# A decoder layer on one core: V's bias moved into the output projection's, the mask on TensorE in the last group, three buffers for self-attention's probabilities

**Profiler page.** The page is one execution under the profiler, slowest core; times in us unless marked ns, Lnnn a source line. Parts: engine busy times, 40 slices in busy tenths (PEclk is TensorE's granted clock), DMA queues, the critical chain, the costliest instruction groups (busy, mean ns, idle before and its releaser), DMA issues.

```text
span 399.0 us, 7582 instructions
## 1 busy us (share of the span) xinstructions
PE 336.9 (84%) x2661; PEld 240.7 (60%) x2661; DVE 263.7 (66%) x942; ACT 154.5 (39%) x301; POOL 113.2 (28%) x203
## 2 busy tenths in 40 slices
...
DMA packets 26702, 42.58 MB, mean 107 GB/s; under 512 B 8153, under 2 KB 18529, under 8 KB 24361
## 3 DMA queue, kind: packets, MB, share of 16 engines
...
...
## 4 chain that ended last, share of the span: by engine, by line
PE 64%; DVE 20%; DMA 5%; issue 4%; ACT 2%; POOL 2%; SPq 2%; POOLq 0%; DVEq 0%; ACTq 0%
DVE x L777 8%; PE bank_a L877 7%; PE bank_a L879 6%; PE bank_a L878 6%; PE bank_a L956 4%; PE bank_a L926 4%; PE bank_b L1021 4%; PE bank_b L1010 4%; PE bank_a L943 3%; PE bank_b L1013 3%; PE bank_b L1011 3%; DVE nma L713 3%; PE bank_b L1056 2%; PE bank_b L1057 2%; PE bank_b L998 2%
## 5 line engine op out<-in xcount | busy, mean ns | idle before, releaser
L777 DVE CUSTOM_DVE_ANT_0 x<-bank_b,mraw 128x128 f32<-128x128 f32 x256 | 59.0, 286 | 8.6 <-PE bank_b L998 2.5
L595 ACT ACTIVATE pb<-bank_b 128x512 f32<-128x512 f32 x64 | 37.6, 600 | 59.7 <-PE bank_b L1013 42.5
L587 ACT ACTIVATE pa<-bank_a 128x512 f32<-128x512 f32 x64 | 37.5, 597 | 25.6 <-PE bank_a L943 13.5
L713 DVE TENSOR_REDUCE nma<-bank_a 128x4 f32<-128x512 f32 x64 | 39.9, 681 | 6.4 <-PE bank_a L926 6.2
L877 PE MATMUL bank_a<-xH,wH 128*128 128x256 f32 x128 | 37.2, 290 | 3.4 <-DVE xL L685 3.4
L1010 PE MATMUL bank_b<-idr,mH 128*128 128x512 f32 x64 | 36.2, 566 | 0.6 <-DVE nmb L777 0.5
L878 PE MATMUL bank_a<-xL,wH 128*128 128x256 f32 x128 | 36.5, 286 | 0.0
L879 PE MATMUL bank_a<-xH,wL 128*128 128x256 f32 x128 | 36.5, 285 | 0.0
L998 PE MATMUL bank_b<-kx,qx 96*128 96x128 bf16 x256 | 26.9, 252 | 11.0 <-DVE nmb L777 8.2
L926 PE MATMUL bank_a<-ks,qs 96*128 96x128 bf16 x256 | 25.2, 250 | 10.6 <-DMA ks<-scr_k 8.4
L998 PEld LDWEIGHTS bank_b<-kx,qx 96*128 96x128 bf16 x256 | 18.4, 112 | 20.4 <-DVE nmb L777 12.4
...
## 6 DMA issues: line engine op xcount, KB each, us to landing
...
```

Source lines behind the costliest of these rows:

```text
L713: dve.tensor_reduce(nma[:, b, 4 * j:4 * j + 4], pa_bank(i, *step)[:].rearrange("p (m t) -> p m t", m=KT), AX.X, ALU.max, negate=True).then ...
L777: last = dve.tensor_tensor_reduce(x2[:, b, r * P:(r + 1) * P], pb_bank(i, *step)[:, r * P:(r + 1) * P], mraw[:], -1.0, -LOWEST, ALU.add, A ...
```

**Starting point.**

| what | before |
|---|---|
| time, median of 3 runs | 401.22 us (400.49 to 401.77) |
| the profiled execution | 400.77 us |
| its span | 399.0 us |
| granted TensorE clock, mean of the span | 0.881 |
| TensorE busy | 336.9 us (84%) |
| VectorE busy | 263.7 us (66%) |
| ScalarE busy | 154.5 us (39%) |
| GpSimd busy | 113.2 us (28%) |
| four score matmuls of cross-attention's `s` step (L998), in the chain at 346.21 us | 0.44 us |
| TensorE busy in 120 to 180 us | 59.97 of 60 us |
| VectorE, V's bias added (line 707) | 5.5 us, x8, 687 ns |
| VectorE, residual added to the output projection, permuted (line 738) | 8.9 us, x8, 1118 ns |
| TensorE's longest waits | 8.4 us at the start (L1064 for line 843), 8.4 us for the stacked keys (L926), 8.7 us in four waits for the routing (L1042), 8.2 us in eleven waits for the masked maxima (L998) |

**Computes.**

```python
def _L0_attn_ref(x, attn_qkvw, attn_qkvb, attn_ow, attn_ob):
    qkv = x @ attn_qkvw + attn_qkvb
    ...
    scores = jnp.einsum('bhqd,bhkd->bhqk', q, k) * scale
    probs = jax.nn.softmax(scores, axis=-1)
    ctx = jnp.einsum('bhqk,bhkd->bhqd', probs, v)
    ctx = jnp.transpose(ctx, (0, 2, 1, 3)).reshape(B, S, H)
    return ctx @ attn_ow + attn_ob
...
def _L0_xattn_ref(q, k, v, start_pos, mask):
    scores = jnp.einsum('bsgrd,btgd->bgrst', xq, xk) / math.sqrt(HEAD_DIM)
    scores = scores + mask
    probs = jax.nn.softmax(scores.astype(jnp.float32), axis=-1).astype(q.dtype)
    out = jnp.einsum('bgrst,btgd->bsgrd', probs, xv)
...
def _L0_ffn_ref(x, weight, bias, gate_w, in_channel_scale, out_channel_scale):
    routing = jax.nn.softmax(router_logits.astype(jnp.float32), axis=1).astype(x.dtype)
    in_scale = routing @ in_channel_scale
    out_scale = routing @ out_channel_scale
    out = xf * in_scale @ ste_sign(weight).T * out_scale + bias
...
x = _layernorm(x + _L0_attn_ref(x, ...), axis=-1)
x = _layernorm(x + _L0_xattn_ref(x, ctx_1024, ctx_1024, 0, mask_SxS2_ff0), axis=-1)
x = _layernorm(x + _L0_ffn_ref(x, ...), axis=-1)
```

**Patch.** It changes these things:
- `pa` has three buffers in place of two.
- V's bias is no longer added to V. Since every row of probabilities sums to one, the bias times the output weights is added to the output bias once (new step `C0.vb`, 12 matmuls). V is then only copied, on ScalarE.
- The output weights' columns are permuted as they are split, so that the projection comes out in the order of `x1`, and the add behind it is not permuted.
- In the last group (`MASKED`) the mask is added in cross-attention's `s` step by two matmuls, and one VectorE reduction takes the four maxima. In the other groups the elementwise output that nobody reads is bf16, in two alternating halves.
- The rows of the maxima are copied by one transfer in place of three.
- ORDER is another one.

```diff
--- before.py
+++ after.py
@@ -31,11 +31,12 @@
...
 VW = 32
-NP = 2
+NP = 3
 NPB = 4
...
 QBLK = 3 * H
+MASKED = NG - 1
@@ -48,53 +49,53 @@
...
-    A0.lc C0.small C0.w:0 A0.xt:0 A0.xt:1 C0.w:1 C0.w:2 B0.cp:0 B0.cp:1 A1.lc A0.xb A0.q:0 C0.sign A0.q:1 A0.q:2
-    A0.ldq:0 A0.q:3 A0.ldk:0 A0.ldq:1 A0.ldk:1 B0.ctx:0 A0.v:1 C0.mask C0.scales A0.v:0 B0.ctx:1 C0.ow A0.s:0,0 A0.s:0,1
...
-    B2.pv:1,0 B2.cx:0 B2.st:1,5 B2.st:1,6 B2.st:1,7 A3.ct:0 B2.ot:1,0 B2.pv:1,1 B3.cp:1 B2.rl:0 B2.ot:1,1 A3.st:1,2
-    B2.rt:0 A3.op:0 A3.st:1,3 A3.pv:1,1 A3.st:1,4 A3.pv:1,2 A3.pv:1,3 A3.st:1,5 A3.st:1,6 A3.pv:1,4 A3.st:1,7 A3.pv:1,5
-    A3.pv:1,6 B2.rr:0 A3.pv:1,7 A3.n1:0 B2.n2:1 B2.is:0 B2.os:0 A3.ot:1,0 A3.ot:1,1 B3.ctx:1 B3.xt:0 B2.cx:1 A3.ct:1
...
+    C0.small C0.w:0 A0.xt:0 A0.xt:1 A0.lc B0.cp:0 B0.cp:1 A1.lc C0.w:1 C0.w:2 A0.q:0 A0.q:1 A0.ldq:0 A0.q:2 A0.q:3 C0.ow
+    A0.v:0 A0.v:1 C0.scales C0.sign C0.swt:3 A0.ldk:0 C0.swt:0 A0.ldk:1 A0.ldq:1 C0.mask C0.vb A0.xb A0.s:0,0 A0.s:0,1
+    A0.s:0,2 A0.s:0,3 A0.s:0,4 A0.s:0,5 A0.s:0,6 A0.s:0,7 C0.swt:1 C0.swt:2 A0.mt:0 C0.rows A0.s:1,0 A0.s:1,1 A0.s:1,2
...
+    A3.st:0,3 A3.pv:0,0 A3.pv:0,1 B2.s:1,4 A3.mt:1 A3.st:0,4 A3.st:0,5 A3.pv:0,2 A3.pv:0,3 B2.s:1,5 B2.s:1,6 B2.pv:0,1
+    B3.cp:0 B2.s:1,7 B2.ot:0,0 A3.st:0,6 A3.pv:0,4 A3.st:0,7 A3.st:1,0 A3.pv:0,5 A3.pv:0,6 A3.pv:0,7 A3.st:1,1 A3.st:1,2
+    B2.mt:1 B3.ctx:0 B3.ldc:0 A3.st:1,3 B2.ot:0,1 A3.ot:0,0 A3.pv:1,0 A3.ot:0,1 A3.pv:1,1 A3.pv:1,2 B2.st:1,0 B2.st:1,1
+    B2.st:1,2 B2.st:1,3 B2.st:1,4 B2.pv:1,0 B2.st:1,5 B2.st:1,6 B2.st:1,7 B2.n2:0 B2.cx:0 A3.ct:0 B2.pv:1,1 B2.ot:1,0
+    A3.pv:1,3 B2.ot:1,1 A3.op:0 A3.st:1,4 B2.rl:0 A3.st:1,5 B2.rt:0 A3.pv:1,4 A3.st:1,6 A3.st:1,7 B3.cp:1 A3.pv:1,5
...
@@ -303,6 +306,9 @@
...
+        def by_dim(ap):
+            return ap.rearrange("p (m d h) -> p m d h", m=KT, d=HD)
+
         def tile_permuted(ap):
@@ -348,13 +354,13 @@
...
             sp.dma_start(graw[:], gate_w).then_inc(ld_small, 16)
+            sp.dma_start(vraw[:], qkvb[2 * H:3 * H].rearrange("(t p) -> t p", p=P)).then_inc(ld_small, 16)
             sp.dma_start(wraw[:, :, H:2 * H], wv[:, :, H:2 * H]).then_inc(ld_w[1], 16)
             sp.dma_start(wraw[:, :, 2 * H:3 * H], wv[:, :, 2 * H:3 * H]).then_inc(ld_w[2], 16)
-            sp.dma_start(vbias[:], qkvb[2 * H:3 * H].partition_broadcast(P)).then_inc(ld_vb, 16)
+            sp.dma_start(obias[:], ob.partition_broadcast(P)).then_inc(ld_ob, 16)
             load_c(0)
...
             sp.dma_start(fraw[:], fw.rearrange("(ot p) n -> p ot n", p=P)).then_inc(ld_fw, 16)
-            sp.dma_start(obias[:], ob.partition_broadcast(P)).then_inc(ld_ob, 16)
             sp.dma_start(mraw[:], mask).then_inc(ld_mask, 16)
@@ -414,10 +420,8 @@
...
                     ring.wait_emptied(sp, i, "mt", b)
-                    for c in range(NPART):
-                        row = dst[SR + c:SR + c + 1, b]
-                        sp.dma_start(row.rearrange("r h m t -> r (h m) t"),
-                                     src[c * HEADS:(c + 1) * HEADS, b, :]).then_inc(done, 16)
+
+                    sp.dma_start(dst[SR:SM, b].rearrange("r h m t -> r (h m) t"), src[:, b, :]).then_inc(done, 16)
                 elif thread == "A" and name == "lc":
@@ -487,12 +491,13 @@
                 if thread == "A" and name == "xb":
                     pool.wait_ge(x_loaded, 16 * (i + 1))
                     if i == 0:
-                        pool.wait_ge(ld_ob, 16)
+                        rb.wait_emptied(pool, 0, "vb")
                     else:
 
                         ra.wait_emptied(pool, i - 1, "op", 1)
                     for b in range(GB):
-                        pool.tensor_tensor(xb[:, b, :], x_in[:, b, :], obias[:], ALU.add).then_inc(xb_made, 1)
+                        pool.tensor_tensor(by_dim(xb[:, b, :]), by_head(x_in[:, b, :]).rearrange("p m h d -> p m d h"),
+                                           by_head(obias[:]).rearrange("p m h d -> p m d h"), ALU.add).then_inc(xb_made, 1)
                 elif thread == "A" and name == "q":
                     j = step[1]
                     part, slot = (qp[:, 0], j) if j < 2 else (kp[:, 2], j - 2)
@@ -547,7 +552,8 @@
                 elif thread == "C" and name == "ow":
...
                     for kt in range(KT):
-                        pool.tensor_tensor(owL[:, kt, :], oraw[:, kt, :], owH[:, kt, :].bitcast(F32), ALU.subtract).then_inc(ow_low, 1)
+                        pool.tensor_tensor(by_dim(owL[:, kt, :]), by_head(oraw[:, kt, :]).rearrange("p m h d -> p m d h"),
+                                           by_dim(owH[:, kt, :].bitcast(F32)), ALU.subtract).then_inc(ow_low, 1)
@@ -576,6 +582,13 @@
...
                     last.then_inc(a_first, 1)
+                elif thread == "A" and name == "v":
+                    b = step[1]
+                    ra.wait_full(act, i, *step)
+                    if i == 0:
+                        act.wait_ge(ones_a, 1)
+                    act.activation(va[:, b].rearrange("p (h m) w -> p m h w", m=KT)[:, :, :, 0:HD],
+                                   pa_bank(i, *step)[:].rearrange("p (m h d) -> p m h d", m=KT, d=HD), ACT.Copy).then_inc(*ra.is_empty(i, *step))
                 elif name == "st":
@@ -656,7 +669,7 @@
                 elif thread == "C" and name == "ow":
...
                     for kt in range(KT):
-                        act.activation(owH[:, kt, :], oraw[:, kt, :], ACT.Copy).then_inc(ow_high, 1)
+                        act.activation(by_dim(owH[:, kt, :]), by_head(oraw[:, kt, :]).rearrange("p m h d -> p m d h"), ACT.Copy).then_inc(ow_high, 1)
                 elif thread == "C" and name == "sign":
@@ -698,15 +711,6 @@
...
                     dve.tensor_copy(parts[:, 1, :, 2 * slot:2 * slot + 2, :], wide_a[:, j % 2].rearrange("p (m b t) -> p b m t", m=2, b=GB)).then_inc(a_second, 1)
-                elif thread == "A" and name == "v":
-                    b = step[1]
-                    ra.wait_full(dve, i, *step)
-                    if i == 0:
-                        dve.wait_ge(ld_vb, 16)
-                        dve.wait_ge(ones_a, 1)
-                    dve.tensor_tensor(va[:, b].rearrange("p (h m) w -> p m h w", m=KT)[:, :, :, 0:HD],
-                                      pa_bank(i, *step)[:].rearrange("p (m h d) -> p m h d", m=KT, d=HD),
-                                      vbias[:].rearrange("p (m h d) -> p m h d", m=KT, d=HD), ALU.add).then_inc(*ra.is_empty(i, *step))
                 elif thread == "A" and name == "s":
@@ -735,7 +739,7 @@
...
                     dve.wait_ge(xb_made, n + 1)
-                    dve.tensor_tensor(tile_permuted(x1[:, b, :]), by_head(pa_bank(i, *step)[:]), by_head(xb[:, b, :]), ALU.add).then_inc(*ra.is_empty(i, *step))
+                    dve.tensor_tensor(x1[:, b, :], pa_bank(i, *step)[:], xb[:, b, :], ALU.add).then_inc(*ra.is_empty(i, *step))
                     ra.wait_emptied(dve, i, *step)
@@ -766,15 +770,23 @@
                 elif thread == "B" and name == "s":
...
                     rb.wait_full(dve, i, *step)
-
-                    if g > 0:
-                        rb.wait_emptied(dve, i, "s", b, g - 1)
+                    if i >= MASKED:
+                        dve.tensor_reduce(nmb[:, b, :].rearrange("p (h k) -> p h k", k=KT)[:, 4 * (g % 2):4 * (g % 2) + 4, g // 2],
+                                          pb_bank(i, *step)[:].rearrange("p (r t) -> p r t", r=4), AX.X, ALU.max,
+                                          negate=True).then_inc(*rb.is_empty(i, *step))
+                        continue
+
+
+                    unread = x2[:, b, :].bitcast(BF16)
+                    if g > 1:
+                        rb.wait_emptied(dve, i, "s", b, g - 2)
                     elif i > 0:
...
                         col = (4 * (g % 2) + r) * KT + g // 2
-                        last = dve.tensor_tensor_reduce(x2[:, b, r * P:(r + 1) * P], pb_bank(i, *step)[:, r * P:(r + 1) * P], mraw[:], -1.0, -LOWEST,
+                        part = 4 * (g % 2) + r
+                        last = dve.tensor_tensor_reduce(unread[:, part * P:(part + 1) * P], pb_bank(i, *step)[:, r * P:(r + 1) * P], mraw[:], -1.0, -LOWEST,
                                                         ALU.add, ALU.min, nmb[:, b, col:col + 1])
...
                 elif thread == "B" and name == "ot":
@@ -782,6 +794,8 @@
...
                     rd = rdb[:, 16 * u:16 * u + 16].rearrange("p (r c o) -> p r c o", r=4, o=1)
+                    if u == 0 and i >= MASKED:
+                        dve.wait_ge(out_stored[b], 16 * i)
                     dve.reciprocal(rd, v[:, :, :, HD:HD + 1]).then_inc(recip_b[b], 1)
@@ -839,10 +853,10 @@
...
                 elif thread == "C" and name == "small":
-                    dve.wait_ge(ld_small, 32)
+                    dve.wait_ge(ld_small, 48)
                     dve.tensor_copy(bperm[:].rearrange("p (d h) -> p d h", d=HD), permuted(braw[:])).then_inc(bias_permuted, 1)
                     rb.wait_full(dve, 0, "small")
```

(67 more changed lines are left out.)

23 lines of the change are left out of this document (14 added, 9 removed).

**Effect.** The edit saved 4.5% of the run time.

The changed kernel takes 383.02 us (median of 4, 379.96 to 385.03) against 400.86 us before (median of 4, 399.99 to 401.77): 17.8 us less, a ratio of 0.9548 with a 95% interval of 0.9469 to 0.9627.

A forecast was written before the change was run, and what follows sets the result against it. TensorE was taken to be full and set the pace over most of the span, VectorE only in the last group. Savings of 3.7, about 2 and about 2 us made 7.7 us off 401.2: 393.5 us, between 387 and 400.

The forecast's parts named there:

- relief of VectorE and ScalarE: Middle stages: V's bias and permuted add off VectorE, third probability buffer; about 2 us by shorter gaps and fewer clock drops.
- the place of one load: Before the last group's scores: the new order issues the first sequence's context-key load long before; part of about 2 us less.
- the mask on TensorE: Last group's scores: sixteen sets fall from 17.3 us to 13.6 us, 3.7 us less.
- earlier loads and the single transfer: Last group: first context-key load issued long before, maxima's rows in one transfer instead of three; about 2 us less.
- The cost of a set: Last group's scores, TensorE time per set: about 1.30 us at half clock, 0.70 at full, mean about 0.85.
- TensorE was fuller, as said: Last group's scores: TensorE fuller than before, so the full clock for most of it; granted clock before was 0.62.
- The start: Kernel start: the folded bias's twelve matmuls fall into TensorE's wait for the stacked keys; nothing either way.
- The strongest way to the other side: Last group's scores stay at half clock, 3.5 us more; folded bias delays first scores; ends at 403.7 us; slower: chance 0.09.
- The wait at the start that it named: Kernel start, in the slower case: the folded bias holds the first scores until the output weights are split, some 3 us.

**Why the prediction was right on the side and wrong on the size.**

The prediction was 393.5 us (387 to 400), 7.7 us less than before; measured were 383.0 us, 17.8 us less.

**The main cause, which it missed: the middle of the kernel.** The prediction held that TensorE is full there, that relief of VectorE and ScalarE is therefore worth little, and put it at about 2 us by shorter gaps and fewer clock drops. The middle (from the second residual add of the first group, called the first cut, to that of the last group) went from 234.0 to 217.9 us, 16.1 us. That term was mis-sized by a factor of eight, though it named the mechanism: for the same matmuls TensorE's busy time in the middle fell by 12.3 us, from 219.8 to 207.4 us, as the granted clock rose from 0.93 to 0.99, and its idle time fell by 3.8 us, from 14.3 to 10.5 us. "TensorE busy 59.97 of 60 us" (120 to 180 us) was read as "nothing to gain", but the clock granted at its beginning was 0.50:

```profile
120.00:130.00 10.00, 10.00 (x107) 7.07 (x106) 7.18 (x62) 4.45 (x8) 0.00 (x0) 0.50 0.02 5
```

A full engine at 1.2 GHz is not at its limit. Over those 60 us the mean was 0.92; after, TensorE is busy for 59.07 us of the same window at 1.00. Four times in the middle before the clock fell to the half, each time in or just behind 4 us in which TensorE had been busy for only 1.2 to 2.1 us; between 180 and 184 us it was 1.39 us, and the 8 us behind were granted 0.57. The Trainium skill states that the clock gate has just two states, half and full rate (TensorE: Matmul & The Clock Gate, "What's actually happening"); by that rule a mean such as 0.57 is a mixture, and the traces agree, with 512-column matmuls of 0.43 or 0.23 us in the chain. The same page's "HAM oscillation — how this bites in real kernels" tells of a kernel whose wait before every tile of work brings the half clock back each time; here there were four drops in 234 us before, and one in 218 us after.

**The parts and the order need each other.** The new order alone, with two buffers, took 415.7 us (14.5 us slower than before), and its middle 245.0 us. All the parts with the old order took 402.1 us (ratio 1.0008, no difference), because the folded bias then held the start: the first cut came at 101.9 us in place of 90.1. Their middle, though, took 222.2 us, 11.9 of the 16.1 us less, and 225.4 us with the new order at the start only (397.2 us in all). So most of the term that was put at 2 us comes from relieving the other engines, under either order, and 4 to 8 us of the middle come with the new order. One wait shows how the two meet. TensorE waited for the routing, whose small steps stand in VectorE's queue, for 5.1 us in the middle before, 4.5 us with the parts alone, 3.5 us with the order alone, and not at all with both.

In the changed kernel, undoing one thing alone gave: three transfers of the maxima in place of one 389.1 us, V's copy back on VectorE 390.1, the fused mask-and-maximum instructions of the first three groups as before (float32 output, a wait for the set just before) 387.5, the last group's mask on VectorE 389.1, two buffers with 17 products of probabilities and V one place earlier for them 394.5 (the same places with three buffers: 387.7), the old order behind the start 397.2. Over 383.0 us these losses add up to more than twice the whole gain (6.1 + 7.1 + 4.5 + 6.0 + 11.4 + 14.2 = 49.3 us; by the ratios, which allow for the different chips, 62 us), so they are not separate savings. In the middle the first three of these, and the two buffers, cost 6.0, 5.4, 3.1 and 8.5 us, and TensorE's idle time there rose from 10.5 us to between 12.7 and 15.0 us: each of these durations that grows opens gaps in the order. The prediction argued the new order only by the place of one load, counted the single transfer only in the last group, and took the parts as independent terms.

**The last group.** Forecast were 3.7 us from the mask on TensorE and 2 us from earlier loads and the single transfer. The last part shrank by 2.4 us in all. The cost of a set was well sized (forecast 0.70 us at the full clock and 0.85 in the mean; measured 0.76 us at the full clock, against 1.08 before), and TensorE was fuller, as said: 0.81 granted in that part in place of 0.73. But sixteen times the saving of a set is not what the stretch gained. From the first set to the first transposed scores it took 19.3 us before and 19.1 us after. The first set and a feed-forward product behind it still ran at the half clock, until 322 us, and VectorE's three steps for that product, 0.7 us each, stand among the sets. With the mask back on VectorE alone this stretch took 21.0 us and the whole part 74.8 us, as before the change (74.9), so the mask is what made that part's gain. The loads were overrated: the 2.50 us transfer of the context keys stood in the chain before, but TensorE itself waited for it only this long:

```profile
PE bank_b L998 <- DMA kx<-scr_c: 0.4, 1, 0.4
```

And the last two feed-forward products ran at a granted clock of 0.50, so that 8.2 us passed from the first of them to the last's end (368.3 to 376.5 us), against 6.1 us before (386.3 to 392.4).

**The start.** Forecast was nothing either way; the first cut came 2.7 us later. The 8.4 us wait for the stacked keys was gone, but TensorE waited 3.1 us for the low parts of the output weights, whose permuted split GpSimd did in 7.0 us (4.9 us unpermuted), and 2.8 us for the signs. Ahead of the first cut TensorE was idle for 23.4 us before and 23.7 us after, and busy for 66.7 and 69.1 us. So the twelve matmuls of the folded bias were added to the start rather than hidden in a wait. With the old order the wait for the low parts was 10.7 us.

**The strongest way to the other side** was the last group's scores at the half clock. Of their sixteen sets only the first ran so; from 322.25 us on the clock granted was 1.00. The wait at the start that it named, some 3 us, did come (3.1 us), and was paid for many times over.

What stays open: no run set the clock by itself, so that the 12.3 us of busy time are measured, but that the shorter gaps kept the clock is argued from where it fell. Length times clock (217.6 against 215.7 us in the middle) supposes TensorE to set the pace throughout, and the printed clock is rounded to 0.01, or 2 us here. With two buffers the middle was 226.4 us at a clock of 0.98, so a wait can cost its time without a clock drop as well. The permuted residual add was not undone alone, and no single part was tried under the old order.
